# Three message-passing layers: ScalarE's order changed in the first, the edge-weight product replaced by VectorE additions in the second and third

## The chip, the cores and the metric

One core of a Trainium2 chip runs one program. The metric is the device time of one execution in microseconds (us). The median of three runs of the kernel before is 7943.63 us (7932.5 to 7958.56).

## The reference, cut to what matters

`x` is [100000, 64] float32, with 50,000 edges `src`, `dst`; `dst` is sorted. Four graph layers follow each other, each as `x = layernorm(x + layer(x))`. The third is a stack of three message layers, and it is the only one that the change touches:

```python
def _gnn_layer(nf, traj, src, dst, We, be, Wn, bn):
    ef = jnp.concatenate([nf[src], nf[dst], traj[:, None]], axis=-1)      # traj: one weight for each edge
    msg = leaky_relu(ef @ We.T + be, negative_slope=0.01)
    red = segment_sum(msg, dst, num_segments=nf.shape[0])
    h = jnp.concatenate([nf, red], axis=-1)
    return leaky_relu(h @ Wn.T + bn, negative_slope=0.01)
h = nf
for We, be, Wn, bn in params:      # three layers
    h = _gnn_layer(h, traj, src, dst, We, be, Wn, bn)
```

The message of an edge is therefore a leaky ReLU of four parts: source row times one block of `We`, target row times another block, edge weight times the last column of `We` (called the weight's row below), and the bias `be`.

## The kernel before, in words

The edges are cut into 98 groups of 512 (four columns of 128, written `k`). The program is a list of passes over these groups. The passes that matter are M with layer 0 (called M0 here: first message layer; it also finishes the rows of all nodes that no edge touches and writes them out), then M with layers 1 and 2 (called M1: second and third message layer). A short "fix" pass joins the group borders after each. Every engine has its own instruction list, written out by hand, and walks the groups in a loop (`steps`) with software pipelining: in one turn ("step") an engine does the newest work of group `now` and later work of groups that are one to four behind (`m`, `j2`/`old`, `j3`, `j4`). Engines run their lists strictly in the written order and meet at semaphores: `sig(..., name)` counts up, `after(name, n)` waits, and `arrived`/`free` wait for transfers.

**M0, one step.** GpSimd issues eight indirect gathers (L722), four of source rows and four of target rows. VectorE adds and normalises (`s_made` L1350, `sq_summed`, `inverted`, `normed`), makes the one-hot matrices `S` (`pick`, L1076) and `ST` (`mark`, L1083), and serves the node rows, which go through the three `Wn` products one after another in one PSUM bank, `bank[7]`: product (L2178 for `nh0`, L2168 for `nh1`, L2192 for `nh2`), then ScalarE writes 0.01 z + 0.01 b beside it (`eased` L1733, `n_eased2` L1721, `eased3` L1694), then VectorE takes max(z + b, that) (`lift_nodes`, L1342) into the operand of the next product. The three products of one step belong to three different groups, but they share the bank, so each one waits until VectorE has left it. ScalarE's list in a step is: `moved` (L1690), `eased3` (L1694), `squared` (L1573), `sumT`, `squared2`, `hs_moved`, `rooted2` (L1711), `n_squared` (L1716), `rooted`, `n_eased2` (L1721), `more_moved` (L1725), `n_rooted` (L1729), `eased` (L1733), `eased2` (L1736), `sums`.

**M1, one step.** TensorE's list in a step is: `chain` for `now` (L1955 with the row tile `cin`, then four products L1957 with the gathered rows), giving z of the node update of the layer before; `own` for `m` (target product L2119 into bank 2; then the accumulation of `hid`: weight and bias, L2123, a product of 5 rows with 256 columns; source product L2125); `add_up` for `old` (L2140); `spread` for `m` (L2131), which ends `hid` and signals `hid_made`; `project` for `old` (L2148). ScalarE then makes 0.01 hid into `pre` (L1753, `eased2`) and VectorE takes the larger of the two (L1428, `msg_made`). VectorE's list is `pick`, `mark`, the copy of bank 2 into `HS` (L1418), `lift` (L1133), `msg`.

**The transfers.** GpSimd's gathers of group n wait for z of group n-4 (M0: `s_made` of n-4), since the ring `Z` has four slots. All plain transfers are issued from SP's list, in this order in M1, for step g:

```python
after("z_made", now.n - 3)
load("slots_in", ...); load("carry_in", now, cin[now.r], ...)      # Z<-A, cin<-x2Ts or h1Ts
after("marked", now.n - 1)
load("rows_in", ...)                                               # rows<-lrow
after("hid_made", now.n - 1)
load("rows2_in", now, wrw[now.r % 2][0:G, :], ...)                 # wrw<-wrow, 2 KB
after("leaky", c_at.n + 1); load("kept", ...)                      # h1Ts or h2Ts<-hout, of g-2
keep_sums(old)                                                     # A<-sums, of g-4
```

A count of n-1 means: the groups up to n-2 are done. SP waits in order too, so whatever stands behind a wait is issued after it.

Of the kernel before, what the change touches and what calls it, by code (L numbers as in the profile page):

```python
# [11 lines left out]
ALU = mybir.AluOpType  # L12
# [3 lines left out]
P = 128  # L16
D = 64
G = 4
# [12 lines left out]
def build(nc, a, out):  # L31
# [24 lines left out]
    with ctx:  # L56
# [40 lines left out]
        wet = [sb(f"wet{l}", [G + 1, G * D]) for l in range(3)]  # L97
        bas1 = sb("bas1", [P, NB, D])
# [70 lines left out]
        hidT = aux[:, 5376:5632]  # L169

# [64 lines left out]
        bank += [wide[:, s * W:(s + 1) * W] for s in range(4)]  # L235
        pair = [wide[:, h * 2 * W:(h + 1) * 2 * W].rearrange("p (k r d) -> p k r d", k=2, d=D) for h in range(2)]
# [15 lines left out]
        class Count:  # L252

            def __init__(self, name, start):
# [17 lines left out]
                 "x3_made", "counted", "slots_put"])  # L272
# [23 lines left out]
            "M1": ["z_made", "eased", "leaky", "hs_taken", *mlp],  # L296
# [11 lines left out]
            "M1": dict(z_in=G, slots_in=1, carry_in=1, rows_in=1, rows2_in=1, kept=1, sums_out=1),  # L308
# [145 lines left out]
        for l in range(3):  # L454
            note(wet_in[:, l, :], a[f"L2_gnn_We{l}"][:, 2 * D - 1:2 * D + 1])
            for k in range(G):
                note(wet[l][G:G + 1, k * D:(k + 1) * D], a[f"L2_gnn_be{l}"].unsqueeze(0))
        note(piw2, a["L1_gnn_pi_W2"][:, :])
# [38 lines left out]
        def _(sp):  # L497
# [20 lines left out]
            for i, q in enumerate(passes):  # L518
# [85 lines left out]
                elif kind in ("M0", "M1"):  # L604
                    m0 = 1 if kind == "M0" else 0

                    def do(g, q=q, m0=m0, after=after, load=load, keep_sums=keep_sums):
                        now, c_at, old, done = behind(g, 0), behind(g, 2 + m0), behind(g, 4), behind(g, 5)
                        if now:
                            if m0:  # L610
                                after("s_made", now.n - 3)
                                load("carry_in", now, cin[now.r], rows_of(x1s, now))
                            else:
                                after("z_made", now.n - 3)
                                load("slots_in", now, Z[now.r][:, 1, :, :], slots_of(q["table"], now))
                                load("carry_in", now, cin[now.r], rows_of(q["carry"], now))
                            after("marked", now.n - 1)
                            load("rows_in", now, rows[now.r % 2], row_of(lrow, now).partition_broadcast(P))
                            after("hid_made", now.n - 1)
                            load("rows2_in", now, wrw[now.r % 2][0:G, :], wrow[bass.ds(now.n * G, G), :])  # L620
                        if m0 and now:
                            after("n_s_made", now.n - 3)
                            m = parts_of(now)
                            load("carry2_in", now, nZ[now.r].rearrange("p (k d) -> p k d", d=D)[0:m, :, :],
                                 nodes_of(A3, now, m))
                            load("carry2_in", now, nx[now.r], rows_of(X1s, now))
                        if c_at:
# [168 lines left out]
        def _(dve):  # L796
# [250 lines left out]
            dve.wait_ge(w_moved, 4)  # L1047
            dve.sem_inc(setup_done, 1)

            for i, q in enumerate(passes):  # L1050
# [357 lines left out]
                elif kind == "M1":  # L1408
                    l = q["layer"]

                    def do(g, l=l, after=after, sig=sig, arrived=arrived, mark=mark, pick=pick, lift=lift, free=free):
                        now, m = behind(g, 0), behind(g, 1)
                        if m:
                            pick(m)
                            mark(m, "hid_made")
                            after("hs_made", m.n + 1)
                            after("hid_made", m.n - 1)
                            sig(vec.tensor_copy(HS[m.r % 2], tmp8(bank[2][:, 0:G * D])), "hs_taken")  # L1418
# [6 lines left out]
                        if m:  # L1425
                            after("eased2", m.n + 1)
                            after("agg_made", m.n - 1)
                            sig(vec.tensor_tensor(msg[m.r % 2][:, :, :], tmp8(bank[4 + m.r % 2][:, 0:G * D]),  # L1428
                                                  pre[m.r % 2][:, :, :], ALU.max), "msg_made")
# [70 lines left out]
        def _(act):  # L1500
# [44 lines left out]
            sc.copy(fold.rearrange("p b d -> p (b d)"), bank[7]).then_inc(w_moved, 1)  # L1545
            act.wait_ge(setup_done, 1)

            for i, q in enumerate(passes):
# [132 lines left out]
                elif kind == "M0":  # L1681
                    def do(g, after=after, sig=sig, free=free, square=square, root=root, ease=ease, move_sums=move_sums,
                           move_sumT=move_sumT):
                        now, m, j2, j3, j4 = (behind(g, lag) for lag in range(5))
                        old = j2
                        if m:
# [4 lines left out]
                        if j3:  # L1691
                            after("z3_made", j3.n + 1)
                            after("leaky3", j3.n)
                            sig(sc.activation(neased[2], bank[7], ACT.Identity, bias=bns[2][:, :], scale=SLOPE), "eased3")  # L1694
# [12 lines left out]
                        if j4:  # L1707
# [4 lines left out]
                                "rooted2")  # L1712
                        if now:
# [27 lines left out]
                elif kind == "M1":  # L1741
                    l = q["layer"]

                    def do(g, l=l, after=after, sig=sig, ease=ease, move_sums=move_sums, move_sumT=move_sumT):
# [58 lines left out]
        def _(pe):  # L1803
# [90 lines left out]
            pe.wait_ge(w_moved, 3)  # L1894
            for h in range(2):
# [6 lines left out]
            for i, q in enumerate(passes):  # L1902
# [207 lines left out]
                elif kind in ("M0", "M1"):  # L2110
# [3 lines left out]
                    def own(m, hid, ready, moved_, l=l, after=after, sig=sig, arrived=arrived):  # L2114
# [12 lines left out]
                    def spread(m, hid, moved_, after=after, sig=sig):  # L2127
                        after(moved_, m.n + 1)
                        after("marked", m.n + 1)
                        for k in range(G):  # L2130
                            ins = te.matmul(hid[:, k * D:(k + 1) * D], col(ST[m.r % 2], k), HS[m.r % 2][:, k, :],  # L2131
                                            start=False, stop=k == G - 1)
# [61 lines left out]
                    def edges(g, l=l, chain=chain, own=own, spread=spread, add_up=add_up, project=project):  # L2194
# [3 lines left out]
                        if m:  # L2198
                            hid = bank[4 + m.r % 2]
# [92 lines left out]
```

## Time and profile before

| | us |
|---|---|
| median of three runs | 7943.63 |
| profiled execution, its own time | 7924.67 |
| its span, first to last instruction | 7922.9 |
| of it M0 (first to last L1350) | 3910.7 to 5137.2 |
| of it M1, second message layer | about 5213 to 5871 |
| of it M1, third message layer | about 5911 to 6577 |

Busy over the whole span: TensorE 76%, GpSimd 64%, VectorE 62%, ScalarE 31%; mean granted TensorE clock 0.852 of full. These are means over stages with different limits, so each stage is read by itself. In the rows, PE is TensorE, PEld its weight loads, DVE VectorE, ACT ScalarE, POOL GpSimd, SPq and POOLq the queues that issue transfers. A float32 product shows as two records. `[0.82 <-ACT coef L1694]` means that the engine stood idle 0.82 us and that L1694 ended it.

### The profile page before, as it was taken

What the parts mean: (1) busy time and instruction counts of PE and PEld (TensorE: products, weight loads), DVE (VectorE), ACT (ScalarE), POOL (GpSimd) and SP (SyncE); (2) the same over time, 40 slices, a digit from 0 to 9 for tenths busy, and PEclk for the clock granted to TensorE, in tenths of its full rate; (3) what the DMA queues carried; (4) which work ended last, traced back from release to release, by engine and by line L of the source; (5) the groups of instructions that cost most, each with busy time, mean ns of one, the idle gap of its engine ahead of it and who ended that gap; (6) DMA issues with size and microseconds to landing.
All of it is one profiled execution on the core that took longest, in us unless ns stands there. A gap on an engine that the chain in (4) does not pass through costs nothing. (4 is left out here: it accounts for less than half of the span.)

```text
span 7922.9 us, 130568 instructions
## 1 busy us (share of the span) xinstructions
PE 6009.7 (76%) x32320; PEld 4002.8 (51%) x32320; DVE 4929.2 (62%) x10236; ACT 2467.9 (31%) x5341; POOL 5063.3 (64%) x4778
## 2 busy tenths in 40 slices
PE   5666588677666888888677777779978997988544
PEld 1244466555554433433355555556766675555433
DVE  9855766666664766666577777723423335999444
ACT  0044211011111555555354545422222221222232
POOL 0477277677775788888776666445545554555577
PEclk9799755688887999999898889889989998999555
DMA  4055333355554556555565555458858786555343
GB/s 162 15 165 168 96 74 76 74 115 113 118 114 93 111 107 109 109 104 107 95 161 158 151 157 151 147 117 180 185 135 174 177 180 122 145 146 139 101 126 105
DMA packets 780727, 1006.83 MB, mean 127 GB/s; under 512 B 198210, under 2 KB 410306, under 8 KB 780318
## 3 DMA queue, kind: packets, MB, share of 16 engines
q1 hardware_dynamic: 577322, 829.04, 32.6%
q0 software_dynamic: 195936, 147.78, 20.0%
q10 hardware_dynamic: 7316, 28.33, 0.9%
q8 instruction: 52, 0.85, 0.0%
q14 instruction: 101, 0.83, 0.0%
HBM read 640.09 MB, written 364.49 MB: 127 GB/s over the span
## 5 line engine op out<-in xcount | busy, mean ns | idle before, releaser
L722 POOL DMA_INDIRECT Z<-A,csrcI x1960 | 1966.4, 1003 | 1043.3 <-PE bank L1957 515.0
L756 POOL DMA_INDIRECT A<-sums,tgtI x392 | 642.5, 1639 | 145.5 <-issue 117.6
L706 POOL DMA_INDIRECT big<-pay,hI x392 | 390.4, 996 | 397.9 <-DVEq L933 268.4
L722 POOL DMA_INDIRECT Z<-A,srcI x392 | 424.9, 1084 | 252.2 <-DVE sR L1350 151.5
L1957 PEld LDWEIGHTS bank<-ident,Z 128*128 128x128 f32 x3136 | 461.4, 211 | 230.2 <-issue 230.2
L722 POOL DMA_INDIRECT aux<-XC,srcI x392 | 398.4, 1016 | 243.1 <-issue 105.4
L1955 PE MATMUL bank<-cin,wna 128*128 128x512 f32 x588 | 350.6, 681 | 187.8 <-DMA Z<-A,csrcI 59.9
L722 POOL DMA_INDIRECT Z<-A,UI x392 | 407.8, 1040 | 119.5 <-issue 119.5
L1092 DVE TENSOR_TENSOR aux<-wide,coef 128x512 f32<-128x512 f32 x392 | 252.2, 685 | 371.9 <-PE wide L1935 370.9
L775 POOL DMA_INDIRECT out_x<-sums,dstI x391 | 389.6, 996 | 132.1 <-issue 118.9
L722 POOL DMA_INDIRECT big<-in_x,UI x392 | 387.7, 989 | 119.4 <-issue 119.4
L2079 PE MATMUL bank<-big,msg 128*64 128x512 f32 x784 | 385.6, 638 | 97.1 <-ACT msg L1662 97.1
L1957 PE MATMUL bank<-ident,Z 128*128 128x128 f32 x3136 | 453.7, 292 | 0.0
L1590 ACT COPY sums<-bank 128x256 f32<-128x256 f32 x686 | 253.9, 370 | 583.4 <-DMA out_x<-sums,dstI 289.9
L1585 ACT ACTIVATE tmp<-bank,bns 128x512 f32<-128x512 f32 x294 | 202.1, 688 | 703.6 <-PE bank L1957 703.6
L1076 DVE TENSOR_TENSOR S<-iotaF,lcol 128x512 f32<-128x512 f32 x588 | 402.7, 685 | 12.2 <-issue 8.7
L1342 DVE SCALAR_TENSOR_TENSOR aux<-wide,bn,coef 128x512 f32<-128x512 f32 x294 | 220.6, 750 | 278.6 <-ACT coef L1733 93.5
L1101 DVE TENSOR_TENSOR aux<-aux 128x512 f32<-128x512 f32 (+1 forms) x392 | 376.5, 960 | 12.1
L2251 PE MATMUL bank<-msg,ST 128*128 128x64 f32 x784 | 191.7, 426 | 214.6 <-ACT sums L1590 208.3
L1428 DVE TENSOR_TENSOR msg<-wide,pre 128x256 f32<-128x256 f32 x196 | 83.2, 425 | 430.7 <-ACT pre L1753 430.7
L1965 PE MATMUL bank<-BDC,cin 128*128 128x128 f32 x1568 | 312.6, 281 | 34.9 <-DVE ht L1133 33.8
L2131 PE MATMUL wide<-aux,ST 128*128 128x64 f32 x2352 | 318.8, 279 | 0.3 <-DVE ST L1083 0.3
(406 smaller groups left out, 14817.3 us busy)
## 6 DMA issues: line engine op xcount, KB each, us to landing
rows<-lrow SPq DMA_DIRECT2D x392, 256.0 KB
A<-sums SPq DMA_DIRECT2D x588, 128.0 KB, 3.4
Z<-A SPq DMA_DIRECT2D x588, 128.0 KB
Z<-A,csrcI POOLq DMA_INDIRECT x1960
XC<-big SPq DMA_DIRECT2D x97, 260.0 KB, 2.0
A<-coef ACTq DMA_DIRECT2D x1, 25088.0 KB
X1s<-hout SPq DMA_DIRECT2D x98, 256.0 KB
rows<-srow SPq DMA_DIRECT2D x98, 256.0 KB
```

Source lines behind the costliest of these rows:

```text
L706: pool.indirect_dma_start(out=pg[:, t, :, :].rearrange("p e f -> p (e f)"), out_offset=None, in_=pay[:, :], in_offset=bass.IndirectOffsetO ...
L722: pool.indirect_dma_start(out=dst(k), out_offset=None, in_=table, in_offset=bass.IndirectOffsetOnAxis(ap=index[:, n * G + k:n * G + k + 1] ...
L756: pool.indirect_dma_start(out=A3[:, :], out_offset=bass.IndirectOffsetOnAxis(ap=tgtI[:, m * G + k:m * G + k + 1], axis=0), in_=sums[m % 4] ...
L775: pool.indirect_dma_start(out=out[:, :], out_offset=bass.IndirectOffsetOnAxis(ap=dstI[0:m, n * G + k:n * G + k + 1], axis=0), in_=sums[n % ...
L1076: sig(vec.tensor_tensor(S[g.r % 2][:, :, :], bc_k(iotaF[:, :], G), lcol[:, cols(g)].unsqueeze(2).to_broadcast([P, G, P]), ALU.is_equal), " ...
L1101: sig(vec.tensor_tensor(y, x[:, :, 0, :], x[:, :, 1, :], ALU.add), "halved")
L1590: sig(sc.copy(flat(sums[g.r]), ps), "sums_made")
L1955: te.matmul(ps, mat[:, :], x, start=True, stop=False)
L1957: ins = te.matmul(col(ps, k), col(Z[g.r].rearrange("p h k d -> p (h k d)"), k), ident[:, :], start=False, stop=k == G - 1)
L1965: te.matmul(col(ps, k), col(x, k), BDC[:, :], start=True, stop=False)
L2079: ins = te.matmul(bank[0][0:D, :], msg[old.r % 2][:, k, :], same[old.r % 2][:, k, :], start=k == 0, stop=k == G - 1)
L2131: ins = te.matmul(hid[:, k * D:(k + 1) * D], col(ST[m.r % 2], k), HS[m.r % 2][:, k, :], start=False, stop=k == G - 1)
```

## The change

In M0 only ScalarE's order changes. `eased3` goes ahead of `moved`; `n_eased2` goes ahead of `n_squared` and `rooted`; `eased` goes ahead of `n_rooted`. No instruction is added or dropped.

In M1 the product L2123 goes, and with it the transfer `rows2_in` and SP's wait for `hid_made`. VectorE adds the bias while it copies bank 2 into `HS`; it makes edge weight times weight's row into `pre` (`weighed`); when `hid` is done it adds `pre` to it and writes the sum to SBUF (`hid_summed`); and it makes the leaky ReLU from that in one instruction. ScalarE's `eased2` goes. `hid` lies in two banks per group now (128 columns in each), which `hid_at` addresses. In the setup two small products and one ScalarE copy spread the weight's row over 128 partitions, and two broadcast loads bring the bias.

```diff
@@ SP, M1
-                            after("hid_made", now.n - 1)
-                            load("rows2_in", now, wrw[now.r % 2][0:G, :], wrow[bass.ds(now.n * G, G), :])
+                            if m0:
+                                after("hid_made", now.n - 1)
+                                load("rows2_in", now, wrw[now.r % 2][0:G, :], wrow[bass.ds(now.n * G, G), :])
@@ VectorE, M1
-                            sig(vec.tensor_copy(HS[m.r % 2], tmp8(bank[2][:, 0:G * D])), "hs_taken")
+                            sig(vec.tensor_tensor(HS[m.r % 2], tmp8(bank[2][:, 0:G * D]), bc_k(bias_all[:, l - 1, :], G),
+                                                  ALU.add), "hs_taken")
+                            after("hid_summed", m.n - 1)
+                            sig(vec.tensor_tensor(pre[m.r % 2][:, :, :], bc_k(wrow_all[:, l - 1, :], G), bc_d(wgt[:, cols(m)]),
+                                                  ALU.mult), "weighed")
...
-                            after("eased2", m.n + 1)
+                            hid = hsum[m.r % 2]
+                            after("hid_made", m.n + 1)
+                            after("weighed", m.n + 1)
+                            after("msg_made", m.n - 1)
+                            sig(vec.tensor_tensor(hid.rearrange("p k d -> p (k d)").rearrange("p (h w) -> p h w", h=2),
+                                                  hid_at[:, m.r % 2, :, 0:P],
+                                                  flat(pre[m.r % 2]).rearrange("p (h w) -> p h w", h=2), ALU.add),
+                                "hid_summed")
+                            after("hid_summed", m.n + 1)
                             after("agg_made", m.n - 1)
-                            sig(vec.tensor_tensor(msg[m.r % 2][:, :, :], tmp8(bank[4 + m.r % 2][:, 0:G * D]),
-                                                  pre[m.r % 2][:, :, :], ALU.max), "msg_made")
+                            sig(vec.scalar_tensor_tensor(out=msg[m.r % 2][:, :, :], in0=hid, scalar=SLOPE, in1=hid,
+                                                         op0=ALU.mult, op1=ALU.max), "msg_made")
@@ ScalarE, M0
+                        if j3:
+                            after("z3_made", j3.n + 1)
+                            after("leaky3", j3.n)
+                            sig(sc.activation(neased[2], bank[7], ACT.Identity, bias=bns[2][:, :], scale=SLOPE), "eased3")
                         if m:
                             after("turned", m.n + 1)
                             free("kept", m)
                             after("hid_made", m.n - 3)
                             sig(sc.copy(hout[m.r], bank[0]), "moved")
-                        if j3:
-                            after("z3_made", j3.n + 1)
-                            after("leaky3", j3.n)
-                            sig(sc.activation(neased[2], bank[7], ACT.Identity, bias=bns[2][:, :], scale=SLOPE), "eased3")
...
+                        if j2:
+                            after("z2_made", j2.n + 1)
+                            after("leaky2", j2.n)
+                            sig(sc.activation(neased[1], bank[7], ACT.Identity, bias=bns[1][:, :], scale=SLOPE), "n_eased2")
                         if now:
                             after("n_s_made", now.n + 1)
                             after("n_sq_summed", now.n)
                             sig(sc.activation(nsq, nsum, ACT.Square), "n_squared")
                             root(now, 8)
-                        if j2:
-                            after("z2_made", j2.n + 1)
-                            after("leaky2", j2.n)
-                            sig(sc.activation(neased[1], bank[7], ACT.Identity, bias=bns[1][:, :], scale=SLOPE), "n_eased2")
                         if m:
                             after("more_turned", m.n + 1)
                             after("z_made", m.n - 1)
                             sig(sc.copy(nT[m.r % 2], bank[6]), "more_moved")
+                            after("z_made", m.n + 1)
+                            after("leaky", m.n)
+                            sig(sc.activation(neased[0], bank[7], ACT.Identity, bias=bns[0][:, :], scale=SLOPE), "eased")
                         if now:
                             after("n_sq_summed", now.n + 1)
                             after("n_inverted", now.n)
                             sig(sc.activation(nstd[:, :], nvs[:, :], ACT.Sqrt, bias=epst[:, :], scale=1.0 / D), "n_rooted")
                         if m:
-                            after("z_made", m.n + 1)
-                            after("leaky", m.n)
-                            sig(sc.activation(neased[0], bank[7], ACT.Identity, bias=bns[0][:, :], scale=SLOPE), "eased")
                             after("hid_made", m.n + 1)
                             after("msg_made", m.n - 1)
                             sig(sc.mul(flat(pre[m.r % 2]), bank[4 + m.r % 2][:, 0:G * D], SLOPE), "eased2")
@@ ScalarE, M1
-                        if m:
-                            after("hid_made", m.n + 1)
-                            after("msg_made", m.n - 1)
-                            sig(sc.mul(flat(pre[m.r % 2]), bank[4 + m.r % 2][:, 0:G * D], SLOPE), "eased2")
@@ TensorE, own
-                        arrived("rows2_in", m)
-                        after("msg_made", m.n - 1)
-                        te.matmul(hid[:, 0:G * D], wrw[m.r % 2][:, :], wet[l][:, :], start=True, stop=False)
+                        if l == 0:
+                            arrived("rows2_in", m)
+                            after("msg_made", m.n - 1)
+                            te.matmul(hid[:, 0:G * D], wrw[m.r % 2][:, :], wet[l][:, :], start=True, stop=False)
+                        else:
+                            after("hid_summed", m.n - 1)
                         for k in range(2):
-                            te.matmul(col(hid, k), col(hout[m.r], k), wes[l][:, :], start=False, stop=False)
+                            te.matmul(col(hid, k) if l == 0 else hid[:, k, 0:P], col(hout[m.r], k), wes[l][:, :],
+                                      start=l > 0, stop=False)
```

## Rows read from the trace of the kernel before

**Rows 1.** By stretch: length, PE, PEld, DVE, ACT, POOL busy, clock, DMA share, GB/s.
```profile
3900.00:5160.00 1260.00, 961.41 (x5072) 668.97 (x5072) 934.28 (x1751) 626.69 (x1463) 829.77 (x782) 0.88 0.54 152
5230.00:5860.00 630.00, 571.98 (x3831) 436.57 (x3831) 246.73 (x482) 173.64 (x382) 359.95 (x379) 0.97 0.80 179
5925.00:6570.00 645.00, 584.34 (x3854) 446.63 (x3856) 249.78 (x485) 174.49 (x384) 363.94 (x382) 0.95 0.80 176
```

**Rows 2.** M0: L1350's starts, then waits: total, times, longest.
```profile
L1350 DVE SCALAR_TENSOR_TENSOR sR<-cin,Z x98: 681/684/693, 3910.7 to 5137.2; 128x512 f32<-128x512 f32 x98
...
DVE aux L1342 <- ACT coef L1694: 92.3, 97, 2.2
...
POOL Z L722 <- DVE sR L1350: 151.5, 72, 3.0
```

**Rows 3.** Timeline of one step of M0: start, duration, instruction, idle before.
```profile
4508.98 1.27 PE L2192 MATMUL wide<-aux,wna 128*128 128x512 f32 x2 [0.41 <-DVE aux L1342]
...
4510.69 0.69 DVE L1350 SCALAR_TENSOR_TENSOR sR<-cin,Z 128x512 f32<-128x512 f32 x1
...
4511.37 0.69 ACT L1694 ACTIVATE coef<-wide,bns 128x512 f32<-128x512 f32 x1
...
4512.20 0.75 DVE L1342 SCALAR_TENSOR_TENSOR aux<-wide,bn,coef 128x512 f32<-128x512 f32 x1 [0.82 <-ACT coef L1694]
...
4513.41 1.02 PE L2168 MATMUL wide<-aux,wna 128*128 128x512 f32 x2
...
4514.57 0.30 ACT L1711 ACTIVATE c<-c,eps 128x8 f32<-128x8 f32 x1 [0.94 <-DVE c L1362]
...
4515.97 0.67 ACT L1721 ACTIVATE coef<-wide,bns 128x512 f32<-128x512 f32 x1
...
4516.68 0.75 DVE L1342 SCALAR_TENSOR_TENSOR aux<-wide,bn,coef 128x512 f32<-128x512 f32 x1 [0.94 <-ACT coef L1721]
...
4517.57 1.10 PE L2178 MATMUL wide<-aux,wna 128*128 128x512 f32 x2 [1.87 <-DVE aux L1342]
...
4519.91 0.30 ACT L1729 ACTIVATE nstd<-nvs,epst 128x8 f32<-128x8 f32 x1 [2.79 <-DVE nvs L1386]
4520.12 0.67 ACT L1733 ACTIVATE coef<-wide,bns 128x512 f32<-128x512 f32 x1
```

**Rows 4.** The four gathers a step of an earlier pass, R2, that read `UI`.
```profile
L722 POOL DMA_INDIRECT big<-in_x,UI x391: 940/945/1472, 1499.6 to 2496.7; - x196
```

**Rows 5.** Waits in M1, stretch 5240 to 5860: SP's queue, then TensorE.
```profile
SPq L529 <- PE wide L2131: 308.3, 95, 9.3
...
PE bank L1955 <- DMA cin<-x2Ts: 56.6, 54, 4.8
```

**Rows 6.** Timeline of one step of M1: SP's queue, VectorE's mark, TensorE's chain.
```profile
5562.53 0.28 SPq L529 DMA_DIRECT2D wrw<-wrow  x1
...
5563.89 0.48 DVE L1083 TENSOR_SCALAR ST<-rows,iotaP 128x512 f32<-128x512 f32 x1
...
5565.06 0.35 SPq L529 DMA_DIRECT2D cin<-x2Ts  x1
...
5570.01 1.12 PE L1955 MATMUL bank<-cin,wna 128*128 128x512 f32 x2 [0.45 <-DMA cin<-x2Ts]
```

**Rows 7.** TensorE in a step of M1 that waited for nothing.
```profile
5365.95 0.69 PE L2123 MATMUL wide<-wet,wrw 5*128 5x256 f32 x2
5366.58 0.71 PE L2125 MATMUL wide<-wes,hout 128*128 128x128 f32 x4
...
5371.55 0.69 PE L2123 MATMUL wide<-wet,wrw 5*128 5x256 f32 x2
```

**Rows 8.** VectorE's L1428 in M1; then `pick` and a gather beside it in M0.
```profile
L1428 DVE TENSOR_TENSOR msg<-wide,pre x196: 423/425/426, 5236.3 to 6575.7; 128x256 f32<-128x256 f32 x196
...
4512.86 0.68 DVE L1076 TENSOR_TENSOR S<-iotaF,lcol 128x512 f32<-128x512 f32 x1
4512.90 1.47 POOL L722 DMA_INDIRECT Z<-A,srcI  x1 [0.30 <-issue]
```

More of the change, by code:

```diff
@@ L97, in build @@
         wet = [sb(f"wet{l}", [G + 1, G * D]) for l in range(3)]
+        wrow_all, bias_all = sb("wrow_all", [P, 2, D]), sb("bias_all", [P, 2, D])
         bas1 = sb("bas1", [P, NB, D])
@@ L169, in build @@
         hidT = aux[:, 5376:5632]
+        hsum = [aux[:, 1024 + s * 256:1280 + s * 256].rearrange("p (k d) -> p k d", d=D) for s in range(2)]
         msgU = [aux[:, 3840 + s * 260:4100 + s * 260].rearrange("p (k d) -> p k d", d=D + 1) for s in range(2)]
@@ L235, in build @@
         bank += [wide[:, s * W:(s + 1) * W] for s in range(4)]
+        hid_at = wide.rearrange("p (b h w) -> p b h w", b=2, h=2)
         pair = [wide[:, h * 2 * W:(h + 1) * 2 * W].rearrange("p (k r d) -> p k r d", k=2, d=D) for h in range(2)]
@@ L271, in build @@
                  "n_sq_summed", "n_inverted", "n_normed",
-                 "x3_made", "counted", "slots_put"])
+                 "x3_made", "counted", "slots_put", "hid_summed"])
         c = {n: Count(n, SEED) for names in by.values() for n in names}
@@ L295, in build @@
             "M0": ["s_made", *norm, "turned", "moved", "hs_moved", *mlp, *nodes],
-            "M1": ["z_made", "eased", "leaky", "hs_taken", *mlp],
+            "M1": ["z_made", "eased", "leaky", "hs_taken", "weighed", "hid_summed", *(n for n in mlp if n != "eased2")],
             "R3": ["z_made", "eased", "leaky", "c_made", "s_made", "squared", "v_made", "rooted", "inverted", "scaled",
@@ L307, in build @@
                        nodes_out=1),
-            "M1": dict(z_in=G, slots_in=1, carry_in=1, rows_in=1, rows2_in=1, kept=1, sums_out=1),
+            "M1": dict(z_in=G, slots_in=1, carry_in=1, rows_in=1, kept=1, sums_out=1),
             "R3": dict(z_in=G, slots_in=1, carry_in=1, carry2_in=1, kept=1, sums_out=1),
@@ L457, in build @@
                 note(wet[l][G:G + 1, k * D:(k + 1) * D], a[f"L2_gnn_be{l}"].unsqueeze(0))
+        for l in range(1, 3):
+            note(bias_all[:, l - 1, :], a[f"L2_gnn_be{l}"].partition_broadcast(P))
         note(piw2, a["L1_gnn_pi_W2"][:, :])
@@ L1046, in _ @@
                  *[vec.tensor_scalar(bns[l][:, :], bn[l][:, :], SLOPE, None, ALU.mult) for l in range(3)])
-            dve.wait_ge(w_moved, 4)
+            dve.wait_ge(w_moved, 5)
             dve.sem_inc(setup_done, 1)
@@ L1545, in _ @@
             sc.copy(fold.rearrange("p b d -> p (b d)"), bank[7]).then_inc(w_moved, 1)
+            sc.copy(wrow_all.rearrange("p l d -> p (l d)"), bank[6][:, 0:2 * D]).then_inc(w_moved, 1)
             act.wait_ge(setup_done, 1)
@@ L1894, in _ @@
             pe.wait_ge(w_moved, 3)
+            for l in range(1, 3):
+                te.matmul(bank[6][:, (l - 1) * D:l * D], ones[0:G, :], wet[l][0:G, 0:D], start=True, stop=True)
             for h in range(2):
@@ L2120, in own, with spread @@
                         sig(ins, "hs_made")
-                        arrived("rows2_in", m)
-                        after("msg_made", m.n - 1)
-                        te.matmul(hid[:, 0:G * D], wrw[m.r % 2][:, :], wet[l][:, :], start=True, stop=False)
+                        if l == 0:
[4 more added lines that the diff above has]
+                            after("hid_summed", m.n - 1)
                         for k in range(2):
-                            te.matmul(col(hid, k), col(hout[m.r], k), wes[l][:, :], start=False, stop=False)
-                    def spread(m, hid, moved_, after=after, sig=sig):
+                            te.matmul(col(hid, k) if l == 0 else hid[:, k, 0:P], col(hout[m.r], k), wes[l][:, :],
+                                      start=l > 0, stop=False)
+                    def spread(m, hid, moved_, l=l, after=after, sig=sig):
                         after(moved_, m.n + 1)
@@ L2130, in spread @@
                         for k in range(G):
-                            ins = te.matmul(hid[:, k * D:(k + 1) * D], col(ST[m.r % 2], k), HS[m.r % 2][:, k, :],
-                                            start=False, stop=k == G - 1)
+                            to = hid[:, k * D:(k + 1) * D] if l == 0 else hid[:, k // 2, k % 2 * D:k % 2 * D + D]
+                            ins = te.matmul(to, col(ST[m.r % 2], k), HS[m.r % 2][:, k, :],
+                                            start=False, stop=k == G - 1 or l > 0 and k % 2 == 1)
                         sig(ins, "hid_made")
@@ L2198, in edges @@
                         if m:
-                            hid = bank[4 + m.r % 2]
+                            hid = hid_at[:, m.r % 2, :, :]
                             own(m, hid, "leaky", "hs_taken")
```

## The prediction

> **What bounds the kernel now.** I read the busy time by stretch first, because the page's means mix passes with different limits, then the waits of each stretch, then one step of each in the timeline. The reader should see two different stories.
>
> In M0 no engine is full [rows 1]: VectorE is busy 934 of 1260 us, TensorE 961, GpSimd 830, the DMA engines 0.54. L1350 runs once a step: (5137.2 - 3910.7) / 97 = 12.64 us a step [rows 2]. VectorE's idle time stands ahead of one instruction: L1342 waits for ScalarE's `eased3` 97 times, 92.3 us in total [rows 2]; the waits for L1721 and L1733 are of the same size, as the single ones show. GpSimd waits 151.5 us for L1350 [rows 2], that is, for a free slot of `Z`: it is not the bound, but near it.
>
> In M1 TensorE is busy 91% at clock 0.97 and 0.95 [rows 1]. A step has 40 TensorE records, so the steps last 630 / (3831 / 40) = 6.58 us and 645 / (3854 / 40) = 6.69 us. A step in which TensorE waited for nothing lasts 5371.55 - 5365.95 = 5.60 us [rows 7]. So about 1 us a step is something else: TensorE waits for `cin` [rows 5], and steps run long because of it (a late tile, or the low clock behind a long wait). Why `cin` is late is seen in SP's queue: it waits 308 us, 3.2 us a step, for L2131, the last product of `hid` [rows 5]. Behind that wait `cin` is issued 2.5 us later, and TensorE gets it 4.95 us after the issue [rows 6]. This tile belongs to the chain two steps on. Wait, issue, landing and the step's work close a loop of two steps, and the timeline shows it tight: 0.45 us idle on `cin`.
>
> **M0, part by part.** Nothing is added or dropped; three ScalarE instructions start earlier.
>
> - `eased3`: its z is ready at about 4510.1 to 4510.25, but L1694 starts at 4511.37, behind `moved`. VectorE is free when L1350 ends, 4511.38, and starts at 4512.20 [rows 3]. In the new order `eased3` ends before 4511. Gain 0.8 us here, 0.5 to 0.8 in general.
> - `n_eased2`: L2168 ends at 4514.43, and ScalarE is free from L1711's end, 4514.87. It ran `n_squared` and `rooted` first, and L1721 at 4515.97. Now it can start at 4514.9. The wait of 0.94 us [rows 3] goes.
> - `eased`: L2178 ends at 4518.67. ScalarE stood at L1729 until 4519.91 for VectorE's sum, idle 2.79 us, and only then ran L1733 [rows 3]. Now `eased` ends at about 4519.35, before VectorE is there. The third wait, 0.94 us like the second, goes.
>
> Together 0.8 + 0.94 + 0.94 = 2.7 us, which leaves VectorE's own list, 12.64 - 2.7 = 10.0 us. What is late next: `moved` stands behind `eased3`, but L2192 comes before the transposes in TensorE's list, so `eased3` is over when these are (about 0.1 us is lost). `n_squared` is read by VectorE some 2.5 us after L1342, so it may be late by 0.6 us for nothing. `more_moved` follows `rooted` and lets L2178 go; in my walk it ends 0.4 us after VectorE has left the bank, which VectorE does not see, since `eased` is still done in time. The loop bank, ScalarE, VectorE, bank comes to about 9.8 us at full clock. In M0 the clock is 0.88 [rows 1], and a TensorE piece of this loop at the low level makes a step longer.
>
> Then GpSimd. Its eight gathers take 829.77 / 782 = 1.061 us each [rows 1] and 0.30 us between two [rows 8]: 8 x 1.36 = 10.9 us. An earlier pass with eight gathers a step ran with GpSimd never waiting: 997 us for 391 of the half that reads `UI`, 10.2 us a step [rows 4]. So GpSimd becomes the bound of M0, at 10.2 to 10.9. I take **10.9**: 97 x (12.64 - 10.9) = **169 us**. The bounds are 97 x (12.64 - 10.2) = 237 us, and 97 x (12.64 - 11.7) = 91 us if only one of the three waits (0.94) disappears.
>
> **M1, part by part.**
>
> - TensorE loses L2123: start to start with L2125 0.63 us [rows 7]. 5.60 - 0.63 = 4.97 us is its new floor. The other products keep their sizes; two banks instead of one cost nothing that a row shows.
> - SP loses one transfer and the wait. Its last gate is now `marked`. In the step shown the mark ends at 5564.37, 1.84 us after `hid_made` [rows 6]; but it belongs to a step earlier than the `hid_made` that SP waited for. With the message later by about 0.1 us, the mark ends 2.0 us after the previous `hid_made`; `rows`, `kept`, `sums`, `Z` go ahead of `cin` at about 0.6 us each, so `cin` is issued 4.4 us after it. Before, it was 2.5 us after the next one, a whole step later: 6.6 + 2.5 = 9.1. With a landing of 4.95 us the loop would allow 2T = 4.4 + 4.95 - 0.7 (from `hid_made` to the next chain), T = 4.3 us. It no longer binds.
> - VectorE gets two more instructions of 128 x 256. One that reads PSUM takes 0.425 us [rows 8]; one on SBUF alone is bounded by `pick`, twice as large, at 0.68 [rows 8], and from below by nothing; I take 0.42. 246.73 us in 95.8 steps are 2.58 us a step [rows 1]; 2.58 + 0.85 = 3.4 us, under the step. Sum and ReLU take 0.9 us after `hid_made`, as long as L1753 and L1428 took, and TensorE reads the message only in the next step behind L2119 and L2125, over 2 us later. The bias rides on the copy into `HS`. `weighed` stands ahead of `lift` and delays it 0.4 us; its row tile is needed in the next step. ScalarE only loses work.
> - GpSimd: 359.95 / 379 = 0.95, plus 0.30: 5.0 us for four gathers. The setup adds a copy and small products, under 1 us.
> - DMA: 0.80 of 6.58 is 5.3 us of all sixteen engines a step [rows 1]. If these packet times stay, no step can be shorter than 5.3. They hold waiting for each other too, so they may shrink, or swell as steps get denser.
>
> TensorE 4.97, GpSimd 5.0, DMA 5.3: three limits lie together, and jitter of the landings adds to the largest. I take **5.5 us**: 97 x (6.58 - 5.5) + 97 x (6.69 - 5.5) = 105 + 115 = **220 us**. The bounds: at 5.0 us 317; at 6.2 us, where transfers still hold each step, 85.
>
> The Trainium skill speaks against part of this. SBUF — State Buffer, section "SBUF: two separate sides": VectorE and GpSimd share a port pair, taken as an exclusive lock by a VectorE instruction with two SBUF inputs against a GpSimd one that reads SBUF, whichever starts first. The trace agrees: the gather that starts inside `pick` takes 1.47 us against a minimum of 0.94 [rows 8, 4]. `weighed` and the new ReLU have two SBUF inputs each; rival 2 prices that from rows.
>
> **Sum.** 169 + 220 = 389 us. The profiled execution's own time 7924.7 (span 7922.9) gives 7536. The runs' median lies 19 us above that execution, so for the median 7943.6 - 389 = **7555 us**, a ratio of 0.951.
>
> **The rivals.**
>
> 1. *M1 hardly moves, for the transfers set it (0.14).* If the DMA engines need their 5.3 us and collide as now, the gate only moves the wait to the landing of `Z` or `cin`. For: share 0.80 with TensorE waiting. Against: the 3.2 us that SP waits are time in which nothing is issued. T = 6.3: 97 x (0.28 + 0.39) = 65; with M0 234: **7710**.
> 2. *The new VectorE instructions block gathers (0.09).* If in each step `pick` catches one gather (1.47 - 0.94 = 0.53) and each new one another (at most about 0.3), GpSimd needs 5.0 + 0.53 + 0.6 = 6.1 us. M1 gains 97 x (0.48 + 0.59) = 104; total 273: **7670**. Against: the gathers' mean in M1 is 0.95, so `pick` catches few now.
> 3. *M0 hardly moves (0.07).* VectorE's waits go but come back as waits on another part of the loop: `moved` and `more_moved` are later. One wait's worth at most: 0.4 us a step, 39 us, and M1's 220: **7685**.
> 4. *Slower: TensorE's clock (0.05).* A denser M1 could leave TensorE waiting in stretches so that it runs at the lower of its two levels (1.2 against 2.4 GHz); 4.97 us of work then take up to 9.9. Each such step costs 4.4 us more than 5.5. The gain of 389 is gone at 389 / 4.4 = 88 of 196 steps; with three quarters of them (147) the time is 7555 + 647 = **8200**. Against: now the clock is 0.96 with TensorE 91% busy, and 4.97 of 5.5 is 90%. TensorE: Matmul & The Clock Gate, section "The HAM clock gate", in the Trainium skill says that too little activity lowers the clock; by that rule M0, where TensorE's gaps shrink, would if anything run faster.
>
> **How the numbers follow.** My own case has 0.62, and its range is 7470 to 7640: M0 at 10.4 to 11.4, M1 at 5.2 to 5.9. Rivals 1 to 3 lie between 7650 and 7720, so the range that leaves out less than 2 in 10 is 7450 (M0 10.4, M1 5.1) to 7720. A measurement tells about 0.3%, 24 us. Faster by more than that: 0.62 + 0.14 + 0.09 + 0.07 = 0.92. Within 0.3%: 0.03, both parts void. Slower: 0.05.
>
> **What the new profile would show.** Right: L1342's waits for L1694, L1721 and L1733 nearly gone, GpSimd's wait for L1350 gone, L1350 every 10.9 us; in M1, SP no longer waits for L2131, TensorE's 38 records every 5.5 us, its wait for `cin` smaller, GpSimd's wait for L1957 under 0.5 us a step (a step of 6.6 less 5.0 of gathers leaves 1.6 now). Wrong would be: M0 under full GpSimd but with gathers longer than 1.06 us; M1 with TensorE waiting for `Z` or `cin` as often as now, or with a clock well below 0.95. The prediction fails most easily in M1's 5.5, which is chosen between three limits and not read.

## The result, and the profile after

The median went from 7942.79 us to **7692.48 us** (four runs, 7681.08 to 7698.37): a ratio of 0.967, interval 0.965 to 0.9691. The forecast was 7555, with a range of 7450 to 7720: the time lies in the range, but the gain is 250 us and not 389. Almost all of it came from M0.

The busy time by stretch (columns as in [rows 1]); M0, then the second and the third layer:

```profile
3900.00:4940.00 1040.00, 864.42 (x5072) 594.31 (x5072) 928.96 (x1751) 632.75 (x1462) 778.61 (x782) 0.98 0.63 184
5025.00:5625.00 600.00, 491.10 (x3459) 399.95 (x3460) 300.23 (x638) 130.26 (x273) 357.52 (x368) 0.92 0.93 180
5710.00:6330.00 620.00, 511.34 (x3592) 417.29 (x3591) 311.00 (x662) 134.93 (x283) 367.50 (x375) 0.91 0.91 180
```

M0: the same 5072 TensorE records fill 1040 us and not 1260, at clock 0.98 in place of 0.88. M1: a step now has 38 records, so it lasts 600 / (3459 / 38) = 6.59 and 620 / (3592 / 38) = 6.56 us in the two layers, against 6.58 and 6.69 [rows 1]. TensorE has less to do and a lower clock (0.92, 0.91); GB/s stayed at 180, but the share of the DMA engines rose from 0.80 to 0.93 and 0.91.

The starts of `s_made` (before: L1350) and of `msg_made` (before: L1428), each with its first and last start:

```profile
L1357 DVE SCALAR_TENSOR_TENSOR sR<-cin,Z x98: 679/692/748, 3912.2 to 4920.6; 128x512 f32<-128x512 f32 x98
L1447 DVE SCALAR_TENSOR_TENSOR msg<-aux x196: 424/424/499, 5014.6 to 6338.6; 128x256 f32<-128x256 f32 x196
```

M0's step is (4920.6 - 3912.2) / 97 = **10.40 us**, 2.24 less than 12.64 [rows 2]: 218 us. Both M1 passes together take 1324.0 us from first to last message, against 6575.7 - 5236.3 = 1339.4 [rows 8]: **15 us**. That sums to 233 of the 236.6 us between the two profiled spans (7922.9 and 7686.3).

Waits in M0 (3950 to 4900), which answer to [rows 2]:

```profile
POOL Z L729 <- issue: 223.1, 732, 0.3
...
DVE sR L1357 <- DMA Z<-A,UI: 45.9, 47, 2.4
...
DVE aux L1349 <- ACT coef L1736: 1.0, 5, 0.2
DVE aux L1349 <- ACT coef L1748: 0.9, 1, 0.9
```

GpSimd waits for nothing but its own issue gap; its wait for `s_made` (151.5 us) is gone, and VectorE hardly waits for ScalarE (92.3 us before for `eased3` alone). Now VectorE waits for gathered rows. In the timeline (start, duration, idle before in brackets) each 0.01 z (L1709, L1736) ends before VectorE comes to it (L1349), unlike in [rows 3].

```profile
4503.48 0.69 ACT L1709 ACTIVATE coef<-wide,bns 128x512 f32<-128x512 f32 x1 [1.07 <-PE wide L2215]
4504.08 0.59 ACT L1714 COPY hout<-bank 128x512 f32<-128x512 f32 x1
4504.98 0.75 DVE L1349 SCALAR_TENSOR_TENSOR aux<-wide,bn,coef 128x512 f32<-128x512 f32 x1
...
4507.59 0.69 ACT L1736 ACTIVATE coef<-wide,bns 128x512 f32<-128x512 f32 x1
4508.43 0.74 DVE L1349 SCALAR_TENSOR_TENSOR aux<-wide,bn,coef 128x512 f32<-128x512 f32 x1
```

Waits in M1 (5025 to 5625): SP's queue, then TensorE and GpSimd. They answer to [rows 5].

```profile
SPq L535 <- DVE ST L1090: 294.4, 92, 10.0
...
POOL Z L729 <- PE bank L1975: 140.6, 59, 8.3
PE bank L1973 <- DMA cin<-x2Ts: 108.0, 56, 6.2
```

SP's long wait did not vanish; it moved to VectorE's mark, which comes late because VectorE waits for TensorE before it. TensorE's wait for `cin` doubled, from 56.6 to 108.0 us. In the timeline of one step:

```profile
5302.64 0.47 DVE L1090 TENSOR_SCALAR ST<-rows,iotaP 128x512 f32<-128x512 f32 x1
5303.29 0.33 SPq L535 DMA_DIRECT2D rows<-lrow  x1
...
5305.58 0.53 SPq L535 DMA_DIRECT2D cin<-x2Ts  x1
...
5314.84 0.69 PE L1973 MATMUL bank<-cin,wna 128*128 128x512 f32 x1 [0.54 <-DMA cin<-x2Ts]
```

The tile issued at 5305.58 is that of the chain at 5314.84: it took 9.26 us, where the same transfer took 4.95 [rows 6]. The pair is typical. With the n-th issue of the second layer set beside its n-th chain, the tiles that TensorE waited for took 5.3 us before (median of 54) and 9.2 us after (median of 56). The transfers themselves became slow. Yet the fastest steps are short: VectorE's L1425 starts again after 4.8 to 4.9 us in about a third of the steps, after 8 to 14 us in about a quarter.

### The profile page after: what moved, and what is told of

Read it like the earlier page. It is cut to its first block and busy times, and to the rows that moved or that the text cites. A ratio compares the mean times of both kernels' runs of the same rounds, so it can differ in the third digit from the quotient of the medians.

```text
span 7686.3 us, 130211 instructions
## 1 busy us (share of the span) xinstructions
PE 5778.2 (75%) x31932; PEld 3877.3 (50%) x31932; DVE 5067.3 (66%) x10628; ACT 2398.1 (31%) x5146; POOL 5031.2 (65%) x4778
## 5 line engine op out<-in xcount | busy, mean ns | idle before, releaser
L729 POOL DMA_INDIRECT Z<-A,csrcI x1960 | 1993.0, 1017 | 1009.0 <-issue 530.3
L1975 PEld LDWEIGHTS bank<-ident,Z 128*128 128x128 f32 x3136 | 492.3, 224 | 241.2 <-issue 241.2
L1973 PE MATMUL bank<-cin,wna 128*128 128x512 f32 x588 | 359.4, 696 | 288.2 <-DMA cin<-x2Ts 108.0
L1975 PE MATMUL bank<-ident,Z 128*128 128x128 f32 x3136 | 485.1, 306 | 0.0
L729 POOL DMA_INDIRECT Z<-A,UI x392 | 398.8, 1017 | 119.5 <-issue 119.5
L729 POOL DMA_INDIRECT Z<-A,srcI x392 | 381.8, 974 | 121.8 <-issue 121.8
L1425 DVE TENSOR_TENSOR aux<-bank,bias_all 128x256 f32<-128x256 f32 x196 | 83.2, 424 | 449.0 <-PE bank L2137 447.5
L1983 PE MATMUL bank<-BDC,cin 128*128 128x128 f32 x1568 | 313.1, 281 | 32.6 <-DVE ht L1140 31.8
L2154 PEld LDWEIGHTS wide<-aux,ST 128*128 128x128 f32 x2352 | 287.4, 193 | 36.8 <-issue 33.0
```

The costliest lines, as they stand in the source:

```text
L729: pool.indirect_dma_start(out=dst(k), out_offset=None, in_=table, in_offset=bass.IndirectOffsetOnAxis(ap=index[:, n * G + k:n * G + k + 1] ...
L1973: te.matmul(ps, mat[:, :], x, start=True, stop=False)
L1975: ins = te.matmul(col(ps, k), col(Z[g.r].rearrange("p h k d -> p (h k d)"), k), ident[:, :], start=False, stop=k == G - 1)
L1983: te.matmul(col(ps, k), col(x, k), BDC[:, :], start=True, stop=False)
L2154: ins = te.matmul(to, col(ST[m.r % 2], k), HS[m.r % 2][:, k, :], start=False, stop=k == G - 1 or l > 0 and k % 2 == 1)
```

## Why transfers are slow: the DMA queues

Queue by queue (packets, MB, share of 16 engines): `q0` carries GpSimd's gathers, 256 bytes a row. M0 of the kernel before, 1260 us, and its M1, stretch 5240 to 5860:

```profile
q0 software_dynamic: 25076, 25.72, 14.4%
...
q0 software_dynamic: 11948, 12.26, 31.8%
```

The kernel after, M0 (1040 us) and M1 (600 us):

```profile
q0 software_dynamic: 25087, 25.74, 15.7%
...
q0 software_dynamic: 11883, 12.19, 44.4%
```

One `q0` packet (one record of a transfer) took 0.144 x 16 x 1260 / 25,076 = 116 ns on average in M0, but 0.318 x 16 x 620 / 11,948 = 264 ns in M1; after the change 104 and 359 ns. The sizes are the same. What differs is the index: M0 gathers by `srcI`, M1 by `csrcI`, the place of the source's update among the updated nodes. Counted in the inputs, only 0.350 of the sources have an incoming edge; the setup sends the others all to one row of zeros (`NONE`). So 333 of a step's 512 reads are of one 256-byte row. That became the theory. Its rivals were that `cin` is issued late, behind SP's wait, and that VectorE's new instructions hold up the gathers. (12.26 MB in 11,948 packets are 1,026 bytes each: about half of the packets hold 2,048 bytes, and the others next to nothing. The expectations below speak of the 2,048-byte ones alone and put them at about twice these means.)

## The experiments

In each, the ratio is to the kernel before on the same chip. Its median differs from chip to chip (7912.5 us for e1 to e4, 7906.72 for e5 to e7, 7947.28 for e8 to e10), so ratios are what to compare.

**One part each.** `e1_m0_order_only` is before with ScalarE's three moves:

```diff
+                        if j3:
+                            after("z3_made", j3.n + 1)
+                            after("leaky3", j3.n)
+                            sig(sc.activation(neased[2], bank[7], ...), "eased3")
                         if m:
...
                             sig(sc.copy(hout[m.r], bank[0]), "moved")
-                        if j3:
...
```

and `n_eased2`, `eased` likewise. `e2_m1_only` is the changed kernel with these three put back.

> The kernel before with ScalarE's new order in M0 alone; M1 as before. My theory, from the two traces: M0 gave nearly all of the gain (step 12.64 to 10.40 us, 97 steps, 218 us) and M1 almost nothing (steps 6.58 and 6.69 before, about 6.5 after). Expected: 7943 - 218 = 7725 us, up to 7735. Rival (the two parts share the gain as predicted, 169 and 220): 7774 us.

> The changed kernel with ScalarE's old order in M0; M1 changed. My theory: M1's part is worth the rest, 250 - 218 = about 30 us, so 7913 us (7900 to 7930), with gather packets in M1 longer than before and the DMA engines over 0.9 busy. Rival (M1's part is worth its predicted 220): 7723 us.

e1: 7687.75 us, ratio 0.9713 (0.9686 to 0.9741), 225 us; 218 were expected. e2: 7863.94, 0.994 (0.9918 to 0.9962), 49 us; about 30 were expected. The two gains add up to the whole within their error (274 against 250). `s_made` in e1 starts over (4925.7 - 3919.1) / 97 = 10.38 us, as in the full change:

```profile
L1350 DVE SCALAR_TENSOR_TENSOR sR<-cin,Z x98: 678/691/761, 3919.1 to 4925.7; 128x512 f32<-128x512 f32 x98
```

So M1's edits are nearly worthless by themselves, and M0 has no part in that: with the old M0, e2's M1 still steps in 600 / (3505 / 38) = 6.50 us.

**The repeated row spread.** A missing source gets `NONE + p`, p its partition: 128 rows of zeros in place of one. The edit was made to the changed kernel (e3) and to the one before (e4):

```diff
+            link(vec.tensor_scalar(work[0], work[0], -1.0, 1.0, ALU.mult, ALU.add))
+            link(vec.scalar_tensor_tensor(out=work[2], in0=work[0], scalar=iotaP[:, :], in1=work[2], op0=ALU.mult,
+                                          op1=ALU.add))
             link(vec.tensor_scalar(slotN, work[2], float(NONE), None, ALU.add))
```

> The changed kernel; a source node without incoming edges (65% of the sources) now points to one of the 128 zero rows behind the table, by its partition, in place of always the same one. Theory A, one repeated 256-byte row makes the gather packets slow (525 us... in ns: 525 before and about 700 after in M1, against 212 and 188 in M0, whose gathers have no such row) and they hold the DMA engines: packets in M1 fall to about 200 to 250 ns, the DMA share from 0.92 to about 0.65, steps from 6.5 to 5.2 us; 196 x 1.3 = 250 us faster than the changed kernel, about 7440 us, some more from the other passes that read the same way. Theory B, the wait only moved in SP's queue (from hid_made to marked) and cin comes late because it is issued late: no difference beyond 25 us, 7690 us. Theory C, VectorE's new instructions hold up the gathers' issue: no difference either.

> The kernel before, with the same spreading of the zero rows and nothing else. Theory A: M1's step falls from 6.6 to the 5.6 to 5.9 us at which TensorE's own work (5.60) and SP's wait for hid_made stand, 196 x 0.8 = about 160 us, 7780 us; only then does the product that the change removes set the step, so e3 gains more over the changed kernel than this gains over the one before. Theory B: 7943 us, no difference.

e3: **7428.16 us** (7425.27 to 7429.87), ratio 0.9389 (0.9364 to 0.9414), where the change alone has 0.967. e4: 7736.3 us, 0.9776 (0.9749 to 0.9802). Both gains were expected by theory A (about 7440 and 7780) and by neither of the others. e3's M1, by stretch, SP's and TensorE's waits, and the queue:

```profile
5025.00:5500.00 475.00, 450.25 (x3472) 369.89 (x3469) 300.91 (x639) 130.72 (x274) 362.06 (x363) 1.00 0.78 227
...
SPq L535 <- DVE ST L1093: 202.8, 91, 3.3
...
POOL Z L729 <- issue: 101.5, 333, 0.3
...
PE bank L1976 <- DMA Z<-A,csrcI: 23.6, 36, 1.4
...
POOL Z L729 <- PE bank L1978: 9.1, 30, 0.3
...
q0 software_dynamic: 11659, 11.97, 17.2%
```

A step is 475 / (3472 / 38) = 5.20 us. TensorE never waits for `cin`; GpSimd waits 9.1 us for TensorE in place of 140.6. A `q0` packet takes 112 ns, as in M0, while 227 GB/s move in place of 180. More bytes a second at a lower DMA share: the engines' time had gone into waiting on one row, not into moving data. e4's M1, likewise:

```profile
5240.00:5770.00 530.00, 528.27 (x3771) 412.08 (x3769) 243.35 (x474) 171.41 (x377) 358.10 (x376) 1.00 0.70 210
...
PE bank L1958 <- DMA cin<-x2Ts: 1.7, 2, 1.4
...
q0 software_dynamic: 12032, 12.34, 12.9%
```

TensorE is busy 528 of 530 us, and the step is 530 / (3771 / 40) = 5.62 us: the unhindered step of [rows 7], 5.60, is now the mean step. SP still waits for L2134, the `hid_made` of before, in this kernel, 215.4 us in the stretch.

**How many rows are enough?** The same edit, with `p >> 6` (e5, two rows) and `p >> 3` (e7, sixteen) in place of p:

```diff
+            link(vec.tensor_scalar(bits[:, 0:1], pI, 6, None, ALU.logical_shift_right))
+            link(vec.tensor_copy(nvs[:, 0:1], bits[:, 0:1]))
```

> The changed kernel, with the sources that have no incoming edge spread over 2 zero rows in place of 1 (128 gave 7428 us against about 7690). Theory A (many reads of one 256-byte row are slow because they are served one after another at one place of the memory): a dose shows; two rows that lie side by side take away part of it at most, gather packets in M1 between 300 and 650 ns, time between 7480 and 7690 us. Rival: something else in that kernel made the difference (where the table's tail lies, the setup's order): then 2 rows do as well as 128, about 7430 us.

> The same with 16 zero rows. Theory A: between the 2-row kernel and the 128-row one, gather packets 220 to 350 ns, 7430 to 7550 us, because the transfers leave M1's path as soon as the packets are short enough. Rival as for 2 rows: about 7430 us.

e5: 7430.48 us, 0.9391 (0.9369 to 0.9414). e7: 7430.79, 0.9394 (0.9375 to 0.9414). M1 of e5 (5025 to 5500), its queue:

```profile
q0 software_dynamic: 11620, 11.92, 16.3%
```

That is 107 ns a packet. The grading that theory A expected of two rows (300 to 650 ns for the large packets, 7480 us or more) did not come: two rows are as good as sixteen or 128. So the theory had to be mended (one row stands only so many reads a microsecond, and two rows share them), and its rival, that something about the row `NONE` or the setup was slow, stood until e8.

**The first explanation of the late `cin`, tested by itself.** In the kernel before, `e6_before_weight_rows_early` lets SP load the weights' rows two steps earlier, with four buffers, so that its queue no longer stands on `hid_made`:

```diff
-        wrw = [sb(f"wrw{s}", [G + 1, P]) for s in range(2)]
+        wrw = [sb(f"wrw{s}", [G + 1, P]) for s in range(4)]
...
-                            after("hid_made", now.n - 1)
-                            load("rows2_in", now, wrw[now.r % 2][0:G, :], wrow[bass.ds(now.n * G, G), :])
+                            after("hid_made", now.n - 3)
+                            load("rows2_in", now, wrw[now.r % 4][0:G, :], wrow[bass.ds(now.n * G, G), :])
```

> The kernel before with four buffers for the edge weights' rows in place of two, so that SP's wait ahead of that 2 KB transfer is for the hid_made of two groups earlier: SP no longer waits for L2131 in M1, all else as before, the product kept, the repeated row kept. The step of my prediction (a loop through SP's wait for hid_made makes cin late): M1's steps fall from 6.6 towards 5.6 us, 7943 - 190 = 7750 us. The other theory (the transfers' own time sets M1, so cin lands as late when it is issued earlier): within 30 us of the kernel before, cin's landing longer than the 4.95 us of before by what it is issued earlier.

7890.92 us, ratio 0.9976 (0.9963 to 0.9989): 0.24%. SP's wait only changed its name, and TensorE's wait for `cin` shrank from 56.6 (54 times) to 40.3 us (31 times):

```profile
SPq L529 <- DVE ST L1083: 280.9, 95, 9.7
...
PE bank L1955 <- DMA cin<-x2Ts: 40.3, 31, 3.5
```

The tiles that TensorE waited for, paired as above, took 8.7 us (median of 31) in place of 5.3: issued earlier, they landed for the most part as late, as the other theory expected. So the wait for `hid_made` did not set M1's time. e4 says the same from the other side: it keeps this wait and steps in 5.62 us.

**A control: another single row.** `e8_after_other_single_row` has the same two added instructions as e3, with the constant 5.0 in place of p: all missing sources read row `NONE + 5`.

> Control: the changed kernel, with all sources that have no incoming edge pointing to one other zero row, five rows on, by the same added setup instructions. Theory A as mended by the 2-row result (one 256-byte row can be read only so many times in a us: 65% of 512 rows in a step of 6.5 us are 51 a us; two rows share the load and both stay under the limit): as slow as the changed kernel, 7660 to 7700 us, gather packets in M1 about 700 ns. Rival (the place of that row in the memory, or the setup, was slow, not the repetition): about 7430 us.

7680.24 us, ratio 0.9655 (0.9629 to 0.9681), that of the change itself (0.965 to 0.9691). Its queue in M1 (5025 to 5625), 352 ns a packet:

```profile
q0 software_dynamic: 11933, 12.24, 43.8%
```

It isn't the row `NONE` itself or the setup; it is the repetition.

**All reads on one row.** `e9_after_all_one_row` makes all 512 reads of a step the row `NONE`, `e10_after_all_two_rows` splits them over two. Both leave out the source's part in the messages of layers 2 and 3 and of the other passes that gather by `csrcI`.

```diff
-            link(vec.tensor_scalar(slotN, work[2], float(NONE), None, ALU.add))
+            link(vec.tensor_scalar(slotN, work[2], 0.0, float(NONE), ALU.mult, ALU.add))
```

> The changed kernel in which every source row that is gathered through csrcI is the same zero row (the messages' source parts are left out: all 512 gathered rows of a step are row NONE). The rate theory: 512 / 51 = 10.0 us a step in M1, the other passes that read through csrcI (R2 10.2 us a step now, R3 7.0 to 7.1) at 10.0 us or just over; in all 196 x 3.5 + 98 x 3 = about 980 us slower than the changed kernel, 8670 us. Rival (the repetition costs a fixed latency for a packet, or scattered rows are the slow ones): M1's step stays at 6.5 or falls to 5.2 us.

> As the kernel before it, with all 512 gathered rows of a step read from two rows, 256 each, also left out of the messages. The rate theory: 256 / 51 = 5.0 us, just under the 5.2 us at which M1 runs without the limit: steps of 5.2 to 5.6 us, 7430 to 7520 us, gather packets between 220 and 500 ns. Rival (any repetition of a row is slow): 6.5 us or more a step.

One timed execution each: e9 8254.34 us (8670 expected), e10 7479.76 us (7430 to 7520 expected). M1 of e9 by stretch, GpSimd's wait, and the queue:

```profile
5100.00:5800.00 700.00, 485.40 (x3052) 390.49 (x3053) 264.13 (x560) 114.67 (x241) 309.67 (x320) 0.82 0.96 135
...
POOL Z L729 <- PE bank L1975: 309.3, 71, 11.5
...
q0 software_dynamic: 10268, 10.54, 58.7%
```

M1 of e10:

```profile
5050.00:5500.00 450.00, 417.24 (x3187) 343.55 (x3186) 276.97 (x587) 119.59 (x252) 337.51 (x342) 0.98 0.94 221
...
q0 software_dynamic: 10913, 11.20, 33.4%
```

e9's step is 700 / (3052 / 38) = 8.72 us: 512 / 8.72 = 59 reads of one row a microsecond on average. I had expected 51 and a step of 10.0 us, taking the rate of the kernel after, 333 / 6.54 = 51, for the row's limit. It isn't, and 59 isn't either: the average holds the 309 us in which GpSimd stood waiting for TensorE. At the start of the second layer, 5020 to 5040, GpSimd issued without a wait, 128 reads every 1.25 us or so, and the row served 0.38 MB / 256 / 20 us = **74 reads a microsecond**, with 85% of the DMA engines' time on them:

```profile
q0 software_dynamic: 365, 0.38, 85.4%
```

So at 51 reads a microsecond the kernel after stands at about 0.7 of the best rate seen. e10's step is 450 / (3187 / 38) = 5.37 us, 95 reads a microsecond over two rows, near the 5.20 of e3.

The packets' mean time follows the average rate on the busiest row: 107 ns at 32 reads a microsecond (e5), 220 at 48 (e10), 264 and 359 at 51 (before and after), 640 at 59 (e9). The rate is not all of it, as the two at 51 show. Why packets are three times longer at an average so far below 74 is not shown; that gathers bunch up behind the row, hold the DMA engines (0.93 busy) and let `cin` and `rows` wait would fit the short and long steps.

## Why the prediction was right in its range and wrong in M1

That the time lies in the range is in part luck. M0 gave 218 us in place of 169; M1 gave 15 to 49 in place of 220, less than its own lower bound of 85. One error made up for a part of the other, and 7692 lies outside the 7470 to 7640 of my own case; only the range that was widened for the rivals holds it. The ends of both ranges are also not the sums of what stands beside them: M0 at 10.4 and M1 at 5.1 us give 7429, not 7450; my own case's two pairs give 7448 and 7681.

- **M0's three waits: right.** VectorE's waits for 0.01 z are gone, and the loop bank, ScalarE, VectorE does not bind. Rival 3 did not come.
- **GpSimd as M0's new bound: right; its term was mis-sized.** "Eight gathers 8 x 1.36 = 10.9": measured 8 x (778.61 / 782 + 0.30) = 8 x 1.30 = 10.4 us, 218 us in place of 169. I took the mean of the kernel before. The gathers of `srcI` fell from 1084 to 974 ns and those of `UI` from 1040 to 1017, since other VectorE instructions now lie beside them. Of 743 gathers in M0 (3950 to 5100) 246 lasted over 1.2 us before, of 739 (3950 to 4900) 81 after. Those that start inside L1388, which has two SBUF inputs (before: L1381), take 1.28 to 1.29 us on average; there are 81 of them before and 48 after. After the change, all 226 that start inside an instruction that reads PSUM take 0.96 us or less. The rule in the Trainium skill (SBUF — State Buffer, "SBUF: two separate sides") that a VectorE instruction with two SBUF inputs shuts out GpSimd's reads agrees with this row:

```profile
4510.24 0.69 DVE L1388 TENSOR_TENSOR attr<-coef,c 128x512 f32<-128x512 f32 x1
4510.34 1.42 POOL L729 DMA_INDIRECT Z<-A,UI  x1 [0.30 <-issue]
```

- **The failed step is the one of M1:** "Wait, issue, landing and the step's work close a loop of two steps", and, with SP's wait gone, "It no longer binds". e6 took SP's wait out of that loop for 0.24%. The landing was entered as a constant 4.95 us; it is what the repeated row sets, and it grew, to 8.7 us in e6 and 9.26 after the change (9.2 in the median), once that wait was gone. With 9.26 in it, the prediction's own sum gives (4.4 + 9.26 - 0.7) / 2 = 6.5 us, the step that was measured. So "TensorE 4.97, GpSimd 5.0, DMA 5.3 ... I take 5.5" became 6.5 to 6.6. The sign that the prediction named for this came: TensorE waited for `cin` 56 times, against 54.
- **The DMA term was misread in kind.** "0.80 of 6.58 is 5.3 us of all sixteen engines": e3 moves the same bytes in 0.78 x 5.20 = 4.1 us. Both my clauses, that packet times hold waiting and may swell, were true, but I gave that case 0.14. The two rows that would have shown it are in one view: `q0` at 31.8% for 12.26 MB in M1, at 14.4% for 25.72 MB in M0, with the DMA queues split by stretch. I read only the sum of the queues. e3 then showed the share of `q0` falling to 17.2% for as many bytes.
- **Rival 1** (transfers set M1: 6.3 us a step, 65 us) came true in M1, with 15 us in the profiles and 49 in e2's timed runs; its 7710 was the 65 on top of M0's forecast 169; with M0's measured 218 it would be 7661. **Rival 2** is out: GpSimd's gathers in M1 have a mean of 357.52 / 368 = 0.97 us. **Rival 4** did not come as a slowdown, but M1's clock did fall: 0.92 in the changed kernel goes with TensorE's long waits, e9, with longer ones, shows 0.82, and with the row spread the clock is 1.00.
- **The costs on VectorE were right:** 0.41 us for `weighed`, 0.42 each for sum and ReLU. The floors were too: 4.97 on TensorE (the shortest steps are 4.8), and 5.0 on GpSimd: in e3, where its idle time is nearly all its own gap, 4 x (362.06 / 363 + 0.30) = 5.2, which is e3's step and so M1's bound once the row is spread.
- **What the product's removal is worth** hangs on the row. With it, 0.2 to 0.6%; with it spread, M1 steps 5.62 in e4 and 5.20 in e3, (5.62 - 5.20) x 194 = 81 us, or 1%.

## What to carry to other kernels

Split the DMA queues by stretch and divide each one's time by its bytes: a queue whose packets, at the same size, cost two or three times more in one stretch than in another is waiting on something, and its busy share is no floor. Look at the data behind a gather: a default row for missing entries is read over and over, and here one more copy of it, for four instructions of setup, gave 3% (e5). Before an instruction is taken off one engine because another wait stands in line behind it, find the cause of the landing time in that loop, not only its length.

## What the hardware showed that I had not expected

- With all reads on one 256-byte row of HBM, sixteen DMA engines read it 59 times a microsecond on average and 74 times over the fullest 20 us (e9); with the row spread, 512 / 5.20 = 98 reads a microsecond were the average (e3). At 51 a microsecond the one row already made gather packets 3 times longer (359 against 112 ns) and the whole core's traffic slower (180 against 227 GB/s). Two rows lift it completely at this load (e5). The two rows of e5 lie side by side, so a neighbour 256 bytes on is far enough. No run here tells where in the memory the reads queue.
- The granted clock followed: 0.97 and 0.95 in M1 before, 0.92 and 0.91 after, 0.82 in e9, 1.00 in e3 and e4. Less work on TensorE between the same long waits for `cin` came with a lower clock.
